# Layer-1 four-head attention: one ring of four for the turned queries, two columns of maxima turned, and three small VectorE operations given to GpSimd

## The edit

The two pairs of buffers for turned queries (96 rows for maxima, 98 rows for scores) become one ring of four, indexed by the tile number. The queries are written once, in rows 0 to 95; at slot 11 only the two columns of the maximum are turned, and ScalarE copies those two rows into rows 96 and 97 of the same buffer. The copy of the queries no longer waits for maxima matmuls of the tile before. Three operations of a tile go from VectorE to GpSimd: the low part of the queries (128x128) and the division of the output rows (128x128), both at the start of GpSimd's tile, and the low part of the maximum (128x4), after the third of its five sums. Before the first tile and after the last they stay on VectorE.

```diff
--- before.py
+++ after.py
@@ -71,6 +71,8 @@
 OUT_SLOT = 14
 SPLIT_SLOT = 3
 OSTEPS = 2
+MSTEPS = 3
+LOW_PIECE = 2
 SUM_PAIR = 2
 
 E1 = 8
@@ -317,7 +319,7 @@
         pm = region.take(HELD, 2 * HM * P)
 
         qmr = sb("qmr", [P, 4, HM * P], F32R)
-        qm, qr = qmr[:, 0:2, :], qmr[:, 2:4, :]
+        rows_of = lambda i: qmr[:, i % 4, :]
         kr = sb("kr", [P, T], F32R)
         ehl = sb("ehl", [P, 2 * ES, 2 * D], F32R)
 
@@ -784,9 +786,33 @@
                 pool.wait_ge(xh_ready, g + 1)
                 pool.tensor_tensor(xl[g], xnT[:, tokens(g)], xh[g].bitcast(F32), ALU.subtract).then_inc(xl_ready, 1)
 
+            def query_low(i, parity):
+
+                q = at(qkv, i)[:, 0:D].rearrange("p (h d) -> p h d", h=HM)
+                pool.wait_ge(q_high_ready, i + 1)
+                pool.tensor_tensor(qtile2[:, parity, :, 2 * DM:3 * DM].bitcast(F32R), q, qtile2[:, parity, :, 0:DM],
+                                   ALU.subtract).then_inc(q_low_ready, 1)
+
+            def shared_divided(i):
+                pool.wait_ge(om_read, OSTEPS * i + 2)
+                dst = at(om, i).rearrange("p (h d) -> p h d", h=HM)
+                pool.tensor_tensor(dst, ol[:, :, :], rsm[:, :].unsqueeze(2).broadcast_to([P, HM, DM]), ALU.mult).then_inc(om_ready, 1)
+
+            def low_maximum(i, parity):
+
+                high, low = (qtile2[:, parity, :, R_ROWS + n] for n in range(2))
+                pool.wait_ge(m_step, i * MSTEPS + 2)
+                pool.tensor_tensor(low.bitcast(F32R), negm[:, :], high, ALU.subtract).then_inc(m_step, 1)
+
             def shared_tile(i, parity, first=False, more=True):
+                if still(i, 2):
+                    query_low(i + 2, parity)
+                if i >= 2:
+                    shared_divided(i - 2)
                 for p in range(POOL_PIECES):
                     whole_sum(i, p, first)
+                    if p == LOW_PIECE and more:
+                        low_maximum(i + 1, 1 - parity)
                 if 0 <= i - HALVES_TILE < ES:
                     expert_halves(i - HALVES_TILE)
                 if i in (6, 10, 14):
@@ -1083,24 +1109,21 @@
                 dve.wait_ge(rden_ready, (i + 1) // 2)
                 dve.tensor_tensor(o1T[:, (i - 1) * P:(i + 1) * P], parts[:, 0, :], rden[:, :], ALU.mult).then_inc(n_ready, 1)
 
-            MSTEPS = 3
-
             def maximum(i, u):
 
                 dve.wait_ge(mx_filled, i * MU + u + 1)
                 b = FIRST_BANKS[u % 5] if i == 0 else MAX_BANKS[(i * MU + u) % 3]
                 dve.tensor_reduce(mxp[:, u // HM, u % HM:u % HM + 1], bank(b), AX.X, ALU.max).then_inc(mx_read, 1)
 
-            def cut_maximum(i, parity):
-
-                high, low = (qtile2[:, parity, :, R_ROWS + n] for n in range(2))
+            def high_maximum(i, parity):
+
                 dve.wait_ge(mx_read, i * MU + MU)
                 dve.wait_ge(tile_ready, i + 1)
+                if i > 0:
+                    dve.wait_ge(m_step, i * MSTEPS)
                 dve.tensor_reduce(negm[:, :], mxp[:, :, :], AX.X, ALU.max, negate=True).then_inc(m_step, 1)
                 dve.wait_ge(m_step, i * MSTEPS + 1)
-                dve.tensor_copy(high.bitcast(F32R), negm[:, :]).then_inc(m_step, 1)
-                dve.wait_ge(m_step, i * MSTEPS + 2)
-                dve.tensor_tensor(low.bitcast(F32R), negm[:, :], high, ALU.subtract).then_inc(m_step, 1)
+                dve.tensor_copy(qtile2[:, parity, :, R_ROWS].bitcast(F32R), negm[:, :]).then_inc(m_step, 1)
 
             def last_sum(i):
 
@@ -1137,7 +1160,9 @@
             for stage, i in chunk_order[:-1]:
                 if stage in steps:
                     steps[stage](i)
-            cut_maximum(0, 0)
+            high_maximum(0, 0)
+            dve.wait_ge(m_step, 2)
+            dve.tensor_tensor(qtile2[:, 0, :, R_ROWS + 1].bitcast(F32R), negm[:, :], qtile2[:, 0, :, R_ROWS], ALU.subtract).then_inc(m_step, 1)
             chunk_out(NT - 1)
 
             def residual1(g):
@@ -1209,11 +1234,7 @@
                         if still(n, 0):
                             maximum(n, u)
                             if u == MU - 1:
-                                cut_maximum(n, 1 - parity)
-                    if t == SPLIT_SLOT and still(i, 2):
-                        query_tile(i + 2, parity)
-                    if t == SPLIT_SLOT and i >= 2:
-                        shared_divided(i - 2)
+                                high_maximum(n, 1 - parity)
                     if t == 1 and not first:
                         last_sum(i - 1)
                     if t == 3 and i in (8, 12):
@@ -1521,14 +1542,11 @@
             def queries(i, parity, first=False):
 
                 act.wait_ge(q_turned, i - 1)
-                if not first:
-
-                    act.wait_ge(mx_filled, (i - 1) * MU)
-                act.activation(qm[0:R_ROWS, parity, :], bank(7)[0:R_ROWS, :], ACT.Copy).then_inc(qm_ready, 1)
+                act.activation(rows_of(i)[0:R_ROWS, :], bank(7)[0:R_ROWS, :], ACT.Copy).then_inc(qm_ready, 1)
 
             def maxima(i, parity):
                 act.wait_ge(m_turned, i + 1)
-                act.activation(qr[0:M_ROWS, parity, :], bank(7)[0:M_ROWS, :], ACT.Copy).then_inc(mr_ready, 1)
+                act.activation(rows_of(i)[R_ROWS:M_ROWS, :], bank(7)[0:M_ROWS - R_ROWS, :], ACT.Copy).then_inc(mr_ready, 1)
 
             def probabilities(i, t, first):
                 n = i * NT + t
@@ -1560,7 +1578,7 @@
 
             def first_queries(i):
                 act.wait_ge(f_filled, fill_of["query", i] + 1)
-                act.activation(qm[0:R_ROWS, i, :], bank(1)[0:R_ROWS, :], ACT.Copy).then_inc(f_drained, 1)
+                act.activation(rows_of(i)[0:R_ROWS, :], bank(1)[0:R_ROWS, :], ACT.Copy).then_inc(f_drained, 1)
 
             act.wait_ge(s_w1, 80)
             steps = dict(k1=keys1, v1=values1, qkv=projected1, cross=cross, query=first_queries,
@@ -2023,7 +2041,7 @@
 
                 seven(mr_ready, i + 1)
                 for h in range(HM):
-                    ins = pe.transpose(bank(7)[0:M_ROWS, P * h:P * (h + 1)], qtile2[:, parity, h, :], ident[:, :])
+                    ins = pe.transpose(bank(7)[0:M_ROWS - R_ROWS, P * h:P * (h + 1)], qtile2[:, parity, h, R_ROWS:M_ROWS], ident[:, :])
                 ins.then_inc(m_turned, 1)
 
             def maximum(i, u, parity, first=False):
@@ -2037,7 +2055,7 @@
                     pe.wait_ge(mx_read, i * MU + u - 2)
                 elif not first and MAX_BANKS[(i * MU + u) % 3] == 0:
                     pe.wait_ge(n_ready, NT // 2)
-                pe.matmul(bank(FIRST_BANKS[u % 5] if first else MAX_BANKS[(i * MU + u) % 3]), qm[0:R_ROWS, parity, h * P:(h + 1) * P], kr[0:R_ROWS, c:c + 512],
+                pe.matmul(bank(FIRST_BANKS[u % 5] if first else MAX_BANKS[(i * MU + u) % 3]), rows_of(i)[0:R_ROWS, h * P:(h + 1) * P], kr[0:R_ROWS, c:c + 512],
                           start=True, stop=True).then_inc(mx_filled, 1)
 
             def scores_t(i, t, parity, first):
@@ -2047,7 +2065,7 @@
                 n = i * NT + t
                 if n >= 3:
                     pe.wait_ge(p_whole, n - 2)
-                pe.matmul(bank(SCORE_BANKS[n % 3]), kr[0:M_ROWS, t * P:(t + 1) * P], qr[0:M_ROWS, parity, :],
+                pe.matmul(bank(SCORE_BANKS[n % 3]), kr[0:M_ROWS, t * P:(t + 1) * P], rows_of(i)[0:M_ROWS, :],
                           start=True, stop=True).then_inc(st_filled, 1)
 
             def weigh(i, r, first):
```

## The program it belongs to

```python
def _L1_ffn_ref(X, g1, g2, Wq, Wkc, Wvc, Wo, Wr, expert_bias, sW1, sW2, sW3, eW1, eW2, eW3):
    nx = _rmsnorm(X, g1)
    Q = (nx @ Wq.T).reshape(B, S, H, dk).transpose(0, 2, 1, 3)      # H = 4, dk = 32
    Kc = nx @ Wkc.T
    Vc = nx @ Wvc.T
    scores = jnp.einsum('bhsd,btd->bhst', Q, Kc) * scale
    attn = jax.nn.softmax(scores, axis=-1)
    out = jnp.einsum('bhst,btd->bhsd', attn, Vc)
    X = X + out.transpose(0, 2, 1, 3).reshape(B, S, d) @ Wo.T
    ...                                                             # router and eight experts
# layer 1, after layer 0 of the same outline (causal attention, then attention and experts):
s = _L1_attn_ref(xn, L1_attn_W_qkv, L1_attn_W_out)
g = _silu(_L1_ffn_ref(xn, ...))
x = x + s * g
```

## Baseline

| what | value |
|---|---|
| time, median of three runs | 645.61 us (644.17 to 647.99) |
| the profiled execution, span | 642.5 us |
| PE busy | 594.6 us (93%) |
| DVE busy | 485.3 us (76%) |
| ACT busy | 351.0 us (55%) |
| POOL busy | 358.2 us (56%) |
| chain that ended last | PE 73%, DVE 12%, POOL 6%, issue 3%, ACT 3%, DMA 2% |

### Its profile

The page is one execution under the profiler, slowest core; times in us unless marked ns, Lnnn a source line. Parts: engine busy times, 40 slices in busy tenths (PEclk is TensorE's granted clock), DMA queues, the critical chain, the costliest instruction groups (busy, mean ns, idle before and its releaser), DMA issues.

```text
span 642.5 us, 12628 instructions
## 1 busy us (share of the span) xinstructions
PE 594.6 (93%) x4528; PEld 400.6 (62%) x4529; DVE 485.3 (76%) x1140; ACT 351.0 (55%) x710; POOL 358.2 (56%) x377
## 2 busy tenths in 40 slices
PE   4888899899989899969999999999999999999996
PEld 2566799667755566545555554555455543788885
DVE  5767345349968778898777787878887875798986
ACT  2645555336855456625777775767576665442222
POOL 6607400176647443607777778887787778415220
PEclk9999999999999999989999999999999998999998
DMA  9801122120000000000000000000000000000101
GB/s 294 347 2 50 51 66 65 41 55 6 0 2 2 2 3 3 3 1 1 1 1 1 1 2 1 2 0 2 1 2 1 1 2 1 1 2 1 34 0 34
DMA packets 16616, 17.33 MB, mean 27 GB/s; under 512 B 1712, under 2 KB 15024, under 8 KB 16176
## 3 DMA queue, kind: packets, MB, share of 16 engines
q1 hardware_dynamic: 15536, 14.49, 6.7%
q0 software_dynamic: 1024, 2.10, 1.1%
HBM read 11.34 MB, written 5.24 MB: 26 GB/s over the span
## 4 chain that ended last, share of the span: by engine, by line
PE 73%; DVE 12%; POOL 6%; issue 3%; ACT 3%; DMA 2%; SPq 0%; DVEq 0%; ACTq 0%; POOLq 0%
PE ps L2060 13%; PE ps L2050 10%; PE ps L2040 8%; PE ps L2188 5%; PE ps L1863 3%; DVE region L1092 3%; PE ps L1770 3%; PE ps L1753 3%; PE ps L2178 2%; PE ps L2180 2%; PE ps L2179 2%; POOL slots_in L626 2%; PE ps L1853 2%; PE ps L1951 2%; PE ps L1967 1%
## 5 line engine op out<-in xcount | busy, mean ns | idle before, releaser
L1092 DVE TENSOR_REDUCE region<-ps 128x1 f32<-128x512 f32 x256 | 160.7, 682 | 38.6 <-PE ps L2040 38.1
L1543 ACT ACTIVATE region<-ps 128x512 f32<-128x512 f32 x256 | 138.2, 600 | 58.7 <-PE ps L2050 58.7
L773 POOL TENSOR_TENSOR region<-region 128x512 f32<-128x512 f32 x80 | 108.9, 1364 | 42.2 <-ACT region L1543 38.5
L2050 PE MATMUL ps<-qmr,kr 98*128 98x512 f32 x256 | 111.9, 441 | 1.8 <-ACT region L1543 1.0
L2040 PE MATMUL ps<-kr,qmr 96*128 96x512 f32 x256 | 102.7, 411 | 2.2 <-DVE region L1092 1.5
L2060 PE MATMUL ps<-region 128*32 128x512 f32 x512 | 93.3, 609 | 0.0
L2067 PE MATMUL ps<-region,ones 128*32 128x512 f32 x192 | 93.1, 607 | 0.2 <-DVE region L1109 0.2
L778 POOL TENSOR_TENSOR region<-region 128x512 f32<-128x512 f32 x64 | 82.0, 1281 | 12.3 <-ACT region L1543 8.6
L2050 PEld LDWEIGHTS ps<-qmr,kr 98*128 98x128 f32 x256 | 48.8, 192 | 54.0 <-issue 28.8
L2040 PEld LDWEIGHTS ps<-kr,qmr 96*128 96x128 f32 x256 | 49.2, 193 | 15.5 <-DVE region L1092 9.0
L1647 ACT ACTIVATE region<-ps 128x512 f32<-128x512 f32 x36 | 21.6, 599 | 56.8 <-PE ps L2180 56.8
(11 more groups left out here) (283 smaller groups left out, 1196.6 us busy)
## 6 DMA issues: line engine op xcount, KB each, us to landing
region<-in_w SPq DMA_DIRECT2D x2, 2048.0 KB, 12.8
slots_in<-zeros SPq DMA_DIRECT2D x1, 1536.0 KB, 9.0
region<-slots_in SPq DMA_DIRECT2D x6, 256.0 KB, 2.8
slots_out<-og SPq DMA_DIRECT2D x6, 256.0 KB, 2.4
e<-in_e SPq DMA_DIRECT2D x1, 1152.0 KB, 15.4
x<-in_x SPq DMA_DIRECT2D x4, 256.0 KB, 3.6
out<-y SPq DMA_DIRECT2D x3, 256.0 KB, 2.3
e<-in_e SPq DMA_DIRECT2D x1, 576.0 KB, 17.5
```

The source lines that it names most:

```text
L773: ins = pool.tensor_tensor(o, held(tiles[0]), held(tiles[1]), ALU.add)
L1092: dve.tensor_reduce(mxp[:, u // HM, u % HM:u % HM + 1], bank(b), AX.X, ALU.max).then_inc(mx_read, 1)
L1543: act.activation(pm[:, t // 2, t % 2 * HM * P:(t % 2 + 1) * HM * P], bank(SCORE_BANKS[n % 3]), ACT.Exp, scale=SCM).then_inc(p_whole, 1)
L2050: pe.matmul(bank(SCORE_BANKS[n % 3]), kr[0:M_ROWS, t * P:(t + 1) * P], qr[0:M_ROWS, parity, :], start=True, stop=True).then_inc(st_filled, 1)
```

## A guess before measuring

The prediction took TensorE to bound the attention. A gain of 0 to 1 us and a stall of 1 to 3 us were summed to +1 us, giving 646.6 us, range 642.5 to 650.0.

## On the chip

Run time stayed within half a per cent, down by 0.35%.

The changed kernel took 643.46 us (median of 20 runs, 640.29 to 645.73), the kernel before 645.32 us in 20 runs beside it (642.78 to 648.34). The ratio is 0.9965 with a 95% interval of 0.9949 to 0.9981: 0.35% faster, small but clear of the noise. The prediction was 646.6 us, slower.

A forecast was written before the change was run, and what follows sets the result against it.

The forecast's parts named there:

- TensorE bounds the attention, and the change takes next to nothing off it.: Attention: TensorE busy all 16.00 us of a 16 us stretch; matmuls with 98 or 128 weight columns take 273 and 272 ns.
- The stall at the turning of the maxima: Turning of maxima: TensorE waits for GpSimd's low maximum 0.1 to 0.2 us in most of 15 tiles, 1 to 3 us lost.
- The sum: Whole kernel: gain of 0 to 1 us and loss of 1 to 3 us, put together as +1 us.
- The gain of VectorE's relief, 0 to 1 us.: Attention tiles: VectorE loses work but TensorE waits for it little, so the gain is 0 to 1 us in all.
- off the path: Attention tiles: VectorE does not set the time, and TensorE waits for it little.
- the 1.5 forecast: Each tile: VectorE loses about 1.5 us, 0.73 of it the low part of the queries.
- GpSimd's two operations of 0.4 us each, in the 1.19 us in which it waited for ScalarE.: GpSimd, before its first sum: the two 128x128 operations, 0.4 us each, fit in its 1.19 us wait for ScalarE.
- The strongest way to the other side: Tiles with extra work: VectorE drains maxima banks sooner, TensorE's small holes close, 641 us; faster by over 0.5% had chance 0.17.

The follow-up runs named there:

- the GpSimd part alone: The three operations moved to GpSimd, maxima still turned as 98 columns into buffers of their own, against the kernel before: 643.86 us, ratio 0.9987.

## Review

### Why the prediction was wrong

The kernel went from 645.32 to 643.46 us (ratio 0.9965, interval 0.9949 to 0.9981); the prediction was about 1 us slower than before.

**Main cause of what was measured.** VectorE's two-operand work collided with GpSimd's sums, and in tile 0 and in five of the later tiles TensorE waited for what VectorE then drained late. Giving the three operations to GpSimd, and changing nothing else, shortened tile 0 from 15.14 to 14.76 us (granted clock 0.81 and 0.80) and the thirteen intervals from the third to the sixteenth turning of maxima from 209.31 to 208.78 us (clock 1.00), 0.84 us in the whole attention. In these thirteen intervals TensorE's weight loads for the maxima waited for VectorE ten times in the kernel before and five times with the three operations gone. The ring and the narrow turning alone brought another 0.25 us, in tile 15. The whole change shortens the attention by 1.08 us against the unchanged program: 0.46 in tile 0, 0.33 in the middle, 0.29 in tile 15. Moving the subtraction (the low part of the queries) in tile 0 alone gave 14.76 us there and nothing elsewhere; doing it twice in tiles 1 to 13 cost 0.94 us, all of it in five of thirteen intervals, and made the waits fifteen.

**TensorE bounds the attention, and the change takes next to nothing off it.** Right for the steady tiles: 16.00 us busy of 16 before and after, and a turning with 2 columns of weights takes 272 ns a matmul where 98 columns took 273. With the ring and the narrow turning alone tile 0 took 15.13 us against 15.14 and the thirteen intervals 209.37 against 209.31; the 0.25 us came in tile 15, where a GpSimd product of 128x4 started just before a VectorE sum instead of behind it and took 0.20 us instead of 0.67. Both kernels with the ring show this and none of the six traces without it.

**The stall at the turning of the maxima, 0.1 to 0.2 us a tile and 1 to 3 us in all: this step failed, and it decided the sign.** The weight load did wait for GpSimd's low maximum, 0.18 us. (The forecast had it ready at 331.25, though its own terms, 330.95 and 0.20, give 331.15; it was ready at 331.21 in a trace that runs 0.09 us later here.) But this wait of the load was no wait of the matmul. The matmul ahead began at 331.13, and the first turning started at 331.36, the same 0.23 us behind it as in the kernel before. In none of the tiles 0 to 13 is that distance more than 0.01 us longer than before. With loads of 98 columns and the low maximum on GpSimd it was the same: a load wait of 0.17 us, and no gap. The stall is 0. The Trainium skill says of this, in "TensorE: Matmul & The Clock Gate", section "Architectural detail: the array is 16× 32×32, not 1× 128×128", that TensorE's queue can pull weight loads ahead of matmuls in flight; the trace agrees, the load begins 0.10 us ahead of its matmul while the one before is under way. The sum was loose besides: 1 to 3 us lost and 0 to 1 gained have their middle at +1.5, not +1.

**The gain of VectorE's relief, 0 to 1 us.** The bound was near what the traces show (1.08 us with the 0.29 of tile 15; 0.84 for the GpSimd part alone) and below what the runs say (1.3 us, give or take 0.4, at an equal clock). The reason given for it was wrong: VectorE was called off the path on the strength of one steady stretch. Tile 0, where TensorE makes two maxima matmuls in each of the first seven slots, has VectorE as its bound. There a matmul of TensorE waits for VectorE in the kernel before (0.57 us in one trace, 0.49 in a second), and none in the changed kernel. The operations taken off VectorE lasted 1.6 us a tile, near the 1.5 forecast, but its busy time fell by only 1.2 us a tile (16.2 us in 14 tiles); what stayed grew in part, the copy of the high maximum from 0.39 to 0.53 us. The step that failed here is taking one tile for all.

**GpSimd's two operations of 0.4 us each, in the 1.19 us in which it waited for ScalarE.** Right: they take 0.43 and 0.40 us there (0.48 and 0.44 on the mean), and 0.39 us of the wait is left.

**The strongest way to the other side** (VectorE drains the banks sooner and the holes of TensorE close, 641 us) is what happened in kind, at two fifths of its size by the medians (1.9 us instead of 4.6). The place was another: tile 0, and five of the later tiles, with only two of the four long ones (over 16.4 us) among them.

**What stays open.** The medians differ by 1.9 us, the traces by 1.08 and the fit at an equal clock by 1.3. Stretches at half clock (1.2 GHz) cost 1.5 us each by the fit and come in about 70% of the runs of either kernel; the one at 537 us in the first profile of the kernel before cost 1.6 us and is absent from a second profile of the same program. How much of the remaining 0.6 to 0.8 us is the luck of the draw can't be told from these runs. Which of the three moved operations brings the gain of tiles 1 to 13 was not run apart, nor how much of it is their own time and how much the wait for GpSimd. All lengths of tiles rest on one trace of each kernel, and two of the unchanged one.

### What to carry to other kernels

Before an engine is called off the path, look at the first and the last tile of a stage, where the pipeline fills and the counts per slot differ, not only at a steady one. Cost a late operand of TensorE at the matmul and not at the weight load: here load waits of 0.15 to 0.18 us ahead of a turning cost nothing, and one of 0.26 us ahead of a matmul of maxima cost 0.09. Where GpSimd runs long sums, a small two-operand operation of VectorE can last as long as the sum still does, so look whether TensorE waits for what VectorE does next; if so, it is worth moving even when both engines have room. When two profiles differ by less than 2 us, compare them piece by piece and with the clock beside each piece.

### What was not expected of the hardware

VectorE's subtraction of 128x128 with both operands in SBUF takes 0.28 us by itself; it took 0.47 us when a GpSimd sum of 1.27 us was under way and 1.40 us against two back to back. Each time it ended within 0.2 us after GpSimd's sum did. VectorE's maxima, which read PSUM, ran through the same sums at 0.62 us apiece. A subtraction that started together with a GpSimd sum took its 0.28 us, and it was the sum that grew, from 1.28 to 1.40 us. The Trainium skill says in "SBUF — State Buffer", section "Who interferes with whom", that a VectorE instruction with two SBUF inputs contends with a GpSimd instruction that reads SBUF; the traces agree.

A second subtraction of the same size beside the first cost nothing in tile 0 (15.15 us against 15.14): of the first one's 0.47 us 0.19 had been a wait for GpSimd's sum, and that sum stood 0.2 us earlier.
